# Experts of a graph and mixture-of-experts layer: second layer transposed, expert loop written out, one buffer for both incoming weights, repair of non-finite values on two tiles at once

### What does this kernel compute?

```python
buf  = zeros((E, C, D)).at[idx, pos_safe].set(x, mode='drop')           # E=8, C=977, D=256
hmid = relu(einsum('ecd,edf->ecf', buf, w1) + b1[:, None, :])            # F=1024
ybuf = einsum('ecf,efd->ecd', hmid, w2) + b2[:, None, :]
y_tok = ybuf[idx, pos_g] * (prb * kept)[:, None]
y = nan_to_num(y_tok, nan=0.0, posinf=10000.0, neginf=-10000.0)
x = x + y
```

### Which lines change?

In the second layer w2 becomes the stationary operand and the hidden values the moving one, so the output comes out transposed (`yT`, 2 blocks of 128 columns by 2 halves of the rows). ScalarE adds the bias, TensorE transposes the result back tile by tile into bank 1, and ScalarE multiplies by the gate. The next expert's rows are transposed into bank 0 alone. w1 and w2 arrive in one buffer (`incoming`) instead of one each. The last four output tiles of an expert are transposed, gated, repaired and stored during the next expert's first layer. The repair works on two tiles at once, and there are four output buffers instead of two. The halves of the rows are 512 and 466 instead of 490 and 488 columns. The b2 broadcast goes away; both biases come as columns at the start. All 8 experts are written out, with semaphores counted from zero, and the semaphores of a stage are cleared at the start of the next one.

```diff
+    incoming = sb("incoming", [P, 2 * FF])
+    w1 = incoming[:, :].rearrange("p (c f) -> p c f", c=2)
+    w2 = incoming[:, :].rearrange("p (k d) -> p k d", k=FT)
-    w1, w2 = sb("w1", [P, 2, FF]), sb("w2", [P, FT, H])
...
 # sync
+    for e in range(NX):
+        if e > 0: sp.wait_ge(w2l_ok, e)
+        sp.dma_start(w1[:, :, :], w1_v[e]).then_inc(w1_in, 16)
+        if e >= 2: sp.wait_ge(yg_ok, (e - 1) * CT)
+        sp.dma_start(xg[:, j, 0:CT - 1, :], ...).then_inc(x_in[j], 16)
+        sp.dma_start(xg[0:CLAST, j, CT - 1, :], ...).then_inc(x_in[j], 16)
+        sp.wait_ge(w1l_ok, e + 1)
+        sp.dma_start(w2[:, :, :], w2_v[e]).then_inc(w2_in, 16)
 # tensor
+    for q in range(Q):                                  # Q = 16
+        if q % FT == 0:
+            pe.wait_ge(xl_ok, CT if e == 0 else e * CT + HT * (q // FT + 1))
+        first_layer(e, q)
+        if e > 0 and q in (1, 3, 5, 7): y_transposes(e - 1, HT + q // 2)
+    pe.wait_ge(w2l_ok, e + 1)
+    if not last: pe.wait_ge(x_in[(e + 1) % 2], 32 * ((e + 1) // 2 + 1))
+    for g in range(G):                                  # G = 4
+        pe.wait_ge(hl_ok, e * Q + FT * (g // DT + 1))
+        for f in range(FT):                             # FT = 8, three matmuls each
+            end = second_layer(e, g, f)                 # w2 stationary, hT moving
+            if f in (1, 5) and not last: x_transposes(e + 1, 2 * g + f // 4)
+            if f in (3, 7) and g >= DT: y_transposes(e, 2 * (g - DT) + f // 4)
-    for t in range(CT):
-        for u in next_tiles(t, last): transposes(e + 1, 1 - j, u)
-        three(s.bank[6 + t % 2][0:rows, 0:H], [((hT_high[:, f, part], hT_low[:, f, part]),
-              (w2_high[:, f, :], w2_low[:, f, :])) for f in range(FT)], y_mm)
 # scalar
+    for q in range(Q):
+        relu(e, q)
+        if q > 0: hidden_high(e, q - 1)
+        if e > 0 and q in (2, 4, 6, 8): gated(e - 1, HT + q // 2 - 1)
+        if q == 9: ... nc.scalar.copy(w2_high, w2)      # was at q == 3
+    hidden_high(e, Q - 1)
+    if not last: ... nc.scalar.copy(w1_high, w1)
+    for g in range(G):
+        for k in range(2):
+            if not last: x_high(e + 1, 2 * g + k)
+            if g >= DT: gated(e, 2 * (g - DT) + k)
+        y_biased(e, g)                                  # yT = bank + b2, Identity activation
 # vector
+    for q in range(Q):
+        hidden_low(e, q)
+        if e > 0 and q in (6, 10): finite(e - 1, q // 4 + 1)
+    for g in range(G):
+        if not last: x_low(e + 1, 2 * g); x_low(e + 1, 2 * g + 1)
+        if g >= DT: finite(e, g - DT)                   # masks and copies on [128, 512]
-    ch.then(v.scalar_tensor_tensor(out=yt, in0=b2b[...], scalar=xg[...], in1=yt, op0=mult, op1=add))
 # gpsimd
+    for e in range(NX):
+        if e > 0: store(e - 1, 2); store(e - 1, 3)      # each waits for its repair
+        g.wait_ge(w2h_ok, e + 1)
+        g.tensor_tensor(w2_low, w2, w2_high, ALU.subtract).then_inc(w2l_ok, 1)
+        if e < NX - 1: ... g.tensor_tensor(w1_low, w1, w1_high, ALU.subtract).then_inc(w1l_ok, 1)
+        store(e, 0); store(e, 1)
```

More of the change, by code:

```diff
@@ L99, in all_but, with clear_spent, __init__, sem @@
         self.eng.wait_ge(self.sem, self.n - last)
+def clear_spent(s, sp):
+    for first, last in s.spent:
+        sp.sem_clear(range(first, last + 1))
+class Stage:
+    def __init__(self, nc, s):
+        self.nc, self.s, self.owned = nc, s, []
+    def sem(self, name, n=None):
+        if n is None:
+            self.owned.append(self.nc.alloc_semaphore(name=name))
+            return self.owned[-1]
+        return [self.sem(f"{name}{k}") for k in range(n)]
+    def __enter__(self):
+        self.s.sem = self.sem
+        return self
+    def __exit__(self, *failed):
+        for h in self.s.to_free:
+            self.nc.release_semaphore(h)
+        self.s.to_free = self.owned
+        self.s.spent = []
+        for n in sorted(h.num for h in self.owned):
+            if self.s.spent and self.s.spent[-1][1] == n - 1:
+                self.s.spent[-1][1] = n
+            else:
+                self.s.spent.append([n, n])
 def apart(s, eng):
@@ L468, in _ @@
             def _(sp):
+                clear_spent(s, sp)
                 for h in range(2):
@@ L1502, in experts, with x_bank @@
         FULL = (CT - 1) * P
+        X_BANK, Y_BANK = 0, 1
         def rows_of(t):
             return P if t < CT - 1 else CLAST
-        def next_tiles(t, last):
-            return () if last else range(min(2 * t, CT), min(2 * t + 2, CT))
         def step(q):
             return q % FT, HALVES[q // FT]
[L1515 to L1521, removed]
+        def x_bank(e, t):
+            return s.bank[t if e == 0 else X_BANK]
         with nc.Block() as block:
@@ L1525, in _ @@
             def _(sp):
[L1526 to L1544, removed]
+                clear_spent(s, sp)
+                sp.dma_start(braw[0:NX * FT, :], a.fb1.rearrange("e (k p) -> (e k) p", p=P)).then_inc(b_in, 16)
+                sp.dma_start(braw[NX * FT:NX * FT + NX * DT, :], a.fb2.rearrange("e (k p) -> (e k) p", p=P)).then_inc(b_in, 16)
+                for e in range(NX):
+                    j = e % 2
+                    if e > 0:
+                        sp.wait_ge(w2l_ok, e)
+                    sp.dma_start(w1[:, :, :], w1_v[e]).then_inc(w1_in, 16)
+                    if e >= 2:
+                        sp.wait_ge(yg_ok, (e - 1) * CT)
+                    sp.dma_start(xg[:, j, 0:CT - 1, :], rows_v[e, 0:FULL, :].rearrange("(t p) w -> p t w", p=P)).then_inc(x_in[j], 16)
+                    sp.dma_start(xg[0:CLAST, j, CT - 1, :], rows_v[e, FULL:CAP, :]).then_inc(x_in[j], 16)
+                    sp.wait_ge(w1l_ok, e + 1)
+                    sp.dma_start(w2[:, :, :], w2_v[e]).then_inc(w2_in, 16)
@@ L1546, in _ @@
             @block.tensor
             def _(pe):
[L1548 to L1555, removed]
+                pe.wait_ge(b_in, 32)
+                nb = NX * FT + NX * DT
@@ L1556, in transposes, with x_transposes @@
+                nc.tensor.transpose(s.bank[Y_BANK][:, 0:nb], braw, s.ident[0:nb, 0:nb]).then_inc(b_tr, 1)
+                pe.wait_ge(b_ok, 1)
+                def x_transposes(e, t):
+                    rows, bank = rows_of(t), x_bank(e, t)
+                    if e > 0:
+                        pe.wait_ge(xl_ok, e * CT + t)
                     for c in range(2):
-                        last = nc.tensor.transpose(s.bank[t % 2][:, c * P:c * P + rows], xg[0:rows, j, t, c * P:(c + 1) * P],
+                        last = nc.tensor.transpose(bank[:, c * P:c * P + rows], xg[0:rows, e % 2, t, c * P:(c + 1) * P],
@@ L1558, in transposes, with y_transposes @@
                                                    s.ident[0:rows, 0:rows])
                     last.then_inc(x_tr, 1)
-                def three(into, terms, signal):
+                def y_transposes(e, t):
+                    rows = rows_of(t)
+                    pe.wait_ge(z_ok, e * G + DT * (t // HT + 1))
+                    if e * CT + t > 0:
+                        pe.wait_ge(yg_ok, e * CT + t)
+                    for c in range(DT):
+                        last = nc.tensor.transpose(s.bank[Y_BANK][0:rows, c * P:(c + 1) * P],
+                                                   yT[:, c, t * P:t * P + rows], s.ident[:, :])
+                    last.then_inc(y_tr, 1)
@@ L1563, in three @@
+                def three(into, terms, first, last):
                     for n, ((lh, ll), (rh, rl)) in enumerate(terms):
-                        nc.tensor.matmul(into, lh, rh, start=n == 0, stop=False)
+                        nc.tensor.matmul(into, lh, rh, start=first and n == 0, stop=False)
                         nc.tensor.matmul(into, lh, rl, start=False, stop=False)
-                        last = nc.tensor.matmul(into, ll, rh, start=False, stop=n == len(terms) - 1)
-                    last.then_inc(signal, 1)
@@ L1569, in expert @@
-                def expert(e, j, turn, last):
-                    pe.wait_ge(xl_ok, XL + (e + 1) * CT + 2)
-                    pe.wait_ge(w1l_ok, W1L + e + 1)
-                    for q in range(Q):
[L1573 to L1579, removed]
-                    if not last:
-                        pe.wait_ge(x_in[1 - j], 48 * (turn + j) + 48)
-                    for t in range(CT):
[L1583 to L1597, removed]
+                        end = nc.tensor.matmul(into, ll, rh, start=False, stop=last and n == len(terms) - 1)
+                    return end
+                def first_layer(e, q):
+                    f, (lo, hi) = step(q)
+                    part = slice(f * P, (f + 1) * P)
+                    if e * Q + q >= 4:
+                        pe.wait_ge(h_ok, e * Q + q - 3)
+                    three(s.bank[2 + q % 4][:, 0:hi - lo],
+                          [((w1_high[:, c, part], w1_low[:, c, part]), (xT_high[:, c, lo:hi], xT_low[:, c, lo:hi]))
+                           for c in range(2)], True, True).then_inc(h_mm, 1)
```

(182 more changed lines are left out.)

82 lines of the change are left out of this document (36 added, 46 removed).

### Where does the old version spend its time?

The page is one execution under the profiler, slowest core; times in us unless marked ns, Lnnn a source line. Parts: engine busy times, 40 slices in busy tenths (PEclk is TensorE's granted clock), DMA queues, the critical chain, the costliest instruction groups (busy, mean ns, idle before and its releaser), DMA issues. The chain is left out here.

```text
span 3491.4 us, 60146 instructions
## 1 busy us (share of the span) xinstructions
PE 2445.6 (70%) x13815; PEld 1815.8 (52%) x13816; DVE 2249.3 (64%) x5305; ACT 1244.4 (36%) x3191; POOL 1925.6 (55%) x1970
## 2 busy tenths in 40 slices
PE   1017767676336537999999999998799861888990
PEld 1003333333224326777777777777544461787880
DVE  8984444444203438888888888888566653776774
ACT  1002111111224324545444445544366511544440
POOL 0037777777776767777777777777400015222215
PEclk7558878778556658999999999999899855999995
DMA  9614444444324534444444444445844413222205
GB/s 352 220 37 147 132 133 137 137 131 135 89 80 126 152 112 111 129 131 129 131 132 128 132 131 130 132 130 126 92 127 133 159 46 114 75 72 76 74 29 151
DMA packets 405270, 430.80 MB, mean 123 GB/s; under 512 B 155961, under 2 KB 325717, under 8 KB 404199
## 3 DMA queue, kind: packets, MB, share of 16 engines
q1 hardware_dynamic: 326007, 260.48, 24.1%
q0 software_dynamic: 79216, 169.80, 18.2%
HBM read 289.83 MB, written 147.67 MB: 125 GB/s over the span
## 5 line engine op out<-in xcount | busy, mean ns | idle before, releaser
L912 POOL DMA_INDIRECT qg<-q_tab,eb x928 | 902.0, 972 | 308.6 <-issue 212.0
L437 POOL DMA_INDIRECT sorted_d<-ea,slot_i x830 | 804.5, 969 | 269.1 <-issue 236.1
L1049 DVE TENSOR_TENSOR hq<-bank,qg 128x512 f32<-128x512 f32 x464 | 319.6, 689 | 148.2 <-DMA qg<-q_tab,eb 83.8
L995 ACT ACTIVATE r_high<-hq 128x256 fp32r<-128x256 f32 x464 | 194.0, 418 | 604.8 <-DVE hq L1049 604.8
L941 PE MATMUL bank<-big_p,ohT 128*128 x1856 | 366.0, 279 | 0.0
L938 PE MATMUL bank<-w1c_high,eaT 128*128 128x256 f32 x928 | 339.8, 366 | 0.0
L927 PE MATMUL bank<-ident_r,onehots 128*128 128x128 f32 x928 | 262.9, 351 | 65.1 <-DVE onehots L1035 42.5
L427 DVE COPY ea<-dst_i 128x10 int32 (+1 forms) x83 | 14.9, 180 | 433.7 <-DMA sorted_d<-ea,slot_i 422.9
L954 PE MATMUL bank<-r_full,onehots 128*128 128x257 f32 x928 | 278.7, 382 | 0.0
L577 PE MATMUL bank<-fused_w,xnT 128*128 128x512 f32 x400 | 242.7, 763 | 35.0 <-ACT xnT L659 35.0
L939 PE MATMUL bank<-w1c_low,eaT 128*128 128x256 f32 x928 | 260.1, 280 | 0.0
(11 more groups left out here) (291 smaller groups left out, 6232.8 us busy)
## 6 DMA issues: line engine op xcount, KB each, us to landing
sorted_d<-big_s SPq DMA_DIRECT2D x116, 264.0 KB
eb<-sorted_d SPq DMA_DIRECT2D x116, 264.0 KB
ea<-in_edge_attr SPq DMA_DIRECT2D x83, 320.0 KB, 3.8
gh_d<-gh SPq DMA_DIRECT2D x50, 384.0 KB
ght<-gh_d SPq DMA_DIRECT2D x50, 384.0 KB, 3.0
w<-in_L_ffn_w SPq DMA_DIRECT2D x16, 1024.0 KB, 5.2
qg<-q_tab,eb POOLq DMA_INDIRECT x928
sorted_d<-ea,slot_i POOLq DMA_INDIRECT x830
```

Source lines behind the costliest of these rows:

```text
L437: g.indirect_dma_start(out=s.sorted_d, out_offset=OFF(ap=slot_i[:, h, j:j + 1], axis=0), in_=ea[:, h, j, :], in_offset=None).then_inc(scat ...
L912: g.indirect_dma_start(out=qg[:, q, j, :], out_offset=None, in_=s.q_tab, in_offset=OFF(ap=eb[:, c, n % LOAD, j, ED:ED + 1].bitcast(I32), a ...
L1049: v.tensor_tensor(hq[:, n % 4, :, :].rearrange("p j f -> p (j f)"), s.bank[2 + b][:, :], qg[:, q, :, :].rearrange("p j f -> p (j f)"), ALU ...
```

### How long did it take before?

| | before |
|---|---|
| median of 3 runs | 3490.22 us (3488.66 to 3490.51) |
| span of the profiled execution | 3491.4 us |
| TensorE matmul busy | 2445.6 us (70%) |
| VectorE busy | 2249.3 us (64%) |
| GpSimd busy | 1925.6 us (55%) |
| ScalarE busy | 1244.4 us (36%) |
| mean granted TensorE clock, whole span | 0.833 |
| stretch 3200 to 3250 us (experts): TensorE, VectorE, ScalarE, GpSimd busy | 42.5, 37.6, 22.0, 9.9 us; clock 0.93 |
| stretch 3250 to 3300 us (experts) | 43.6, 35.8, 24.2, 12.7 us; clock 0.93 |
| ReLU of a first-layer step on ScalarE, 128x490 | 672 ns |
| its cast to the high part, 128x490 | 599 ns |
| load of 1,024 KB of expert weights, issue to landing | 5.2 us |

### What was predicted before the run?

The prediction took a chain from the last repair through stores, w2_low and loads to bound each expert at 68 us: six experts +66, first +3, tail +8, clock +5, start -4, sum +78, 3568 us, between 3515 and 3620.

### What happened to the run time?

The kernel now needs 2.4% more time.

The changed kernel takes 3574.26 us (median of 4 runs, 3571.23 to 3575.86) against 3490.36 us for the kernel before in the same comparison. The ratio is 1.0235, 95% interval 1.0221 to 1.025: slower by 84 us.

The account below looks back on a forecast made before the run.

Parts of the forecast that it names:

- a chain of waits: Experts' stage: last repair, stores, w2_low, then loads of w1 and xg hold TensorE's second layer; 68 us per expert, not 57.
- TensorE was said to gain nothing: Second layer's matmuls: 22.7 us before, 21.4 us after plus about 1.5 us of output transposes.
- The repair of two tiles: VectorE, after step 10 of the first layer: six instructions, about 4.2 us, the last ending about 26 us into the expert.
- The first layer itself: TensorE's first layer in each expert: 96 matmuls at 0.223 us, 21.4 us.
- The end of w2_low: GpSimd, behind the stores issued by 27 us: w2_low takes 4.6 us and ends at 32 us into the expert.
- The two loads: w1 and xg, issued after w2_low: about 1 MB and 5.2 us each, done 42 us into the expert.
- The second layer: TensorE, after the loads: 25 us with its transposes, plus 1 us of small waits, in each expert.
- The first expert: Start of the experts' stage: the first expert adds 3 us to the total.
- the clock's 5 us: TensorE in the experts' stage: clock lost after longer waits adds 5 us to the total.
- The faster start: Start of the experts' stage: a faster start takes 4 us off the total.
- The longer tail: End of the experts' stage: a tail of three serial repairs adds 8 us.
- The way to the other side: Experts' stage: w2_low ends before the first layer, expert about 50 us, kernel near 3435 us; chance of faster 0.09.

Follow-up runs that it names:

- the changed kernel without the chain and the repairs: Changed kernel with w2_high at step 3 instead of 9, w2_low ahead of the last two stores, and the repair of non-finite values left out: 3444.73 us, ratio 0.9858.
- the kernel whose chain was started early: Changed kernel with w2_high at step 3 of the first layer instead of step 9, and w2_low ahead of the two stores: 3485.82 us, ratio 0.9981.

### Why was the prediction right, and which of its terms were off?

- The main cause is a chain of waits that the change creates, and the prediction named it. In each expert w2_low on GpSimd stands behind the stores of a repair that VectorE does late in the first layer, and the loads of w1 and xg, which TensorE needs before its second layer, stand behind w2_low because w1 and w2 share one buffer. TensorE idles 116.8 us ahead of the second layer in the changed kernel. With w2_high moved to step 3 of the first layer, w2_low put ahead of the stores and nothing else changed, the kernel took 3485.82 us: 88 us less, a little more than the 84 us that were lost. With w2_low put ahead of the stores alone it took 3522.94 us, with xg loaded ahead of w1 alone 3525.95 us, with a buffer of its own for w2 (and w2_high at step 12) 3519.57 us: either half of the chain is worth about 50 us. The own buffer and w2_low ahead of the stores together gave 75 us, not the sum.
- TensorE was said to gain nothing from w2 being stationary: half as many matmuls of twice the columns take about as long, and the output transposes eat the small rest. Its busy time in the experts' stage is 399.6 us against 397.4. That holds only roughly, because more of the 399.6 us was spent at the half clock (mean granted clock 0.85 against 0.92); in the changed kernel without the chain and the repairs the same matmuls were busy for 383.7 us at 0.95.
- The repair of two tiles was put at 4.2 us and its last end at 26 us into the expert. It runs from 3176.21 to 3180.21 us, 4.0 us, and ends at 26.5. Two of the three masks take 0.42 us instead of the 0.7 assumed for each of the six instructions, and pauses between the others make up for most of it. The first layer itself was put at 21.4 us and takes 24.1 with its output transposes and the waits for gated tiles; the chain outlasts it, so the sum did not feel this. The end of w2_low was forecast at 32 us and lies at 32.4.
- The two loads were put at 5.2 us each in series, 10.4 us. TensorE restarts 8.2 us after w1 is issued, so this term was 2 us too large. In the expert that starts at 3153.7 us w1 lands 5.0 us after its issue, and xg, issued 0.4 us behind it, needs only about 3 us more.
- The second layer was put at 25 us and 1 us of waits. It takes 27.6 us, because the first 13 matmuls after the wait start 0.43 us apart instead of 0.23 (about 2.6 us). The granted clock was 0.50 from 3194.0 to 3198.5 us and 0.97 from 3199 to 3222 us, after 16.5 us without a matmul. The Trainium skill ("TensorE: Matmul & The Clock Gate", Part 1) says that the array runs at half its 2.4 GHz when it comes out of idleness and at the full rate once it is busy; by that rule, the trace agrees. The prediction had a term of 5 us in all for this; an estimate from one restart on each side gives more: at about 1.6 us above what the kernel before paid (its 3.55 us wait was followed by nine matmuls 0.21 us apart instead of 0.12, about 1 us), it is nearer 11 us for seven restarts, and these are part of the 67.8 us per expert rather than a term beside it.
- The errors in the loads and in the second layer cancel: 68 us per expert forecast, 67.8 measured (57.0 before), so that the six middle experts add 65 us where 66 were forecast. The first expert was put at 3 us more and takes 1.5 us more.
- The sum left out the last expert. It takes 56.2 us from its first matmul to its last of the second layer instead of 48.1: TensorE waits 8.4 us in it for w2_low behind the stores. These 8 us, put at nothing, are offset by the clock's 5 us, which were counted beside the experts, and by the 1.5 us too many for the first one. That the sum came within 6 us is therefore in part luck, while the chain was foreseen, and its length per expert with two errors that cancel.
- The faster start was put at 4 us: the first layer begins 13.9 us into the stage instead of 17.8. The longer tail was put at 8 us: from the end of the last matmul of the second layer to the next stage it is 22.4 us (3480.3 to 3502.7) instead of 14.0 (3404.3 to 3418.4), so 8.4. With the repairs left out of the kernel whose chain was started early, this stretch falls from 22.4 to 14.8 us, so the repairs account for most of it.
- Not forecast: 4.9 us lost ahead of the experts' stage. It is scatter of the execution rather than the change, since with the same code there and only w2_low put ahead of the stores the stage began at 2939.8 us (between 2938.9 and 2942.2 us in the other edits), against 2943.9 in the changed kernel and 2939.0 before.
- The sum was +78 us, the measurement is +84 us.
- The way to the other side (repairs keep up, both loads land together, near 3435 us) did not open: the repair ends 2.4 us and w2_low 8.3 us after TensorE has finished the first layer.

A part of the loss that the changed layout would bring even without the chain is hidden by it. With w2_high and w2_low made early the first layer grows from 24 to 28 us and the second takes 27.3 to 30.5 us, and an expert takes 56.5 us, half a microsecond less than before. With the repairs taken out as well the second layer takes 23.9 us, an expert 51.5 us and the kernel 3444.73 us. So with the repairs in place the transposed second layer buys next to nothing here, and VectorE's repairs are what holds the experts then. What the kernel before would gain without its repairs was not measured.

### What carries over to other kernels?

When a change lets two transfers share a buffer, follow the release of that buffer back through every engine's program order: here a cheap store issue, standing ahead of the subtraction that frees the buffer, made TensorE wait for VectorE's slowest and least urgent work. An engine that issues stores should not have them ahead of work that others need, unless what the stores wait for is certain to come earlier. And where TensorE waits with nothing named as the releaser, look at the queue's timeline for the transfer issued just before the wait ends.

### What did the runs show of the hardware?

VectorE slows beside GpSimd's subtraction in some instructions and not in others. The low part of the hidden values reads two operands from SBUF; three of them took 5.74 us while w2_low ran in the changed kernel and two took 4.69 us with the early chain, against 0.65 to 0.69 us for one alone. They ended 1.6 and 1.2 us after the subtraction did, about what three and two of them take alone, as if they had stood still until then. The changed kernel's timelines of GpSimd and VectorE:

```profile
3181.59 4.51 POOL L1806 TENSOR_TENSOR w_low<-incoming,w_high 128x2048 fp32r<-128x2048 f32 x1
...
3181.98 5.74 DVE L1749 TENSOR_TENSOR hT_low<-hid,hT_high 128x466 fp32r<-128x466 f32 x3 [0.69 <-ACT hT_high L1677]
```

The low part of x reads one operand from PSUM and one from SBUF, and took 0.41 to 0.43 us (128x256) whether GpSimd was subtracting or not. VectorE's timeline in the kernel with w2_high at step 3 and w2_low ahead of the stores shows a low part of the hidden values with GpSimd idle (w2_low had ended at 3184.76 us), and one of x in the middle of w1_low (3205.31 to 3209.90 us).

```profile
3186.64 0.69 DVE L1749 TENSOR_TENSOR hT_low<-hid,hT_high 128x512 fp32r<-128x512 f32 x1 [0.72 <-ACT hT_high L1677]
...
3206.90 0.43 DVE L1743 TENSOR_TENSOR xT_low<-bank,xT_high 128x256 fp32r<-128x256 f32 x1 [0.94 <-ACT xT_high L1663]
```

The Trainium skill ("GPSIMD Engine Reference", section 1, Specifications) says that GpSimd shares its SBUF interfaces with VectorE and gets in the way of instructions with two SBUF inputs (or in a two-port mode); by that rule, the trace agrees. The place of such a subtraction is therefore a choice: beside the low part of x shown here it cost nothing, beside those of the hidden values it cost VectorE 3.5 to 4 us, what was left of its 4.5 us when they began.
